# Attention on one core: row maxima in two buffers, and two operand loads issued earlier on the SyncE queue

**Profiler page.** One profiled execution on the slowest core, in us unless ns is written; L12 is line 12 of the kernel. 1 busy time (PEld: TensorE's weight loads), 2 busy tenths in 40 slices (PEclk: granted clock), 3 DMA queues, 4 the chain that ended last, 5 costly groups with the idle time before them and its releaser, 6 DMA issues. The chain is left out here.

```text
span 1183.1 us, 30904 instructions
## 1 busy us (share of the span) xinstructions
PE 1009.2 (85%) x10716; PEld 604.2 (51%) x10717; DVE 782.2 (66%) x1436; ACT 641.2 (54%) x1144; POOL 383.9 (32%) x542
## 2 busy tenths in 40 slices
PE   5488686999859899979789999999988599999696
PEld 2256576886434455536535554455545255554242
DVE  8844242453668899828767677677775788995345
ACT  4712242443536677753256767766656277777364
POOL 2154577665054555553030000000000155555011
PEclk9689697999878999989889999999999699999698
DMA  9588743542653333342000000000017233331002
GB/s 281 207 261 258 241 112 97 161 137 62 197 191 92 106 108 109 87 144 72 0 1 1 0 0 1 0 0 0 0 59 261 82 88 108 109 111 46 1 1 71
DMA packets 166612, 114.18 MB, mean 97 GB/s; under 512 B 15732, under 2 KB 160383, under 8 KB 166547
## 3 DMA queue, kind: packets, MB, share of 16 engines
q1 hardware_dynamic: 161938, 104.40, 29.4%
q0 software_dynamic: 4608, 8.93, 2.2%
HBM read 77.04 MB, written 37.29 MB: 97 GB/s over the span
## 5 line engine op out<-in xcount | busy, mean ns | idle before, releaser
L1685 ACT ACTIVATE at_p<-banks 128x512 f32<-128x512 f32 x384 | 222.6, 597 | 93.6 <-PE banks L1559 89.9
L1701 DVE TENSOR_REDUCE at_mx<-banks 128x12 f32<-128x1536 f32 x128 | 224.2, 1758 | 44.5 <-PE banks L1544 41.8
L1499 POOL TENSOR_SCALAR_AFFINE_SELECT at_p<-at_p 128x512 f32<-128x512 f32 x256 | 159.3, 634 | 163.3 <-ACT at_p L1685 157.0
L1559 PE MATMUL banks<-at_qbl,at_kst 128*128 128x512 f16 x384 | 143.1, 391 | 1.5 <-ACT at_p L1685 1.5
L1491 POOL COPY at_va<-v_all 128x128 f32 (+1 forms) x64 | 16.8, 292 | 306.3 <-PEq L1518 306.3
L1970 PE MATMUL banks<-f_h_hi,w_hi_h 128*128 128x512 f16 x256 | 97.2, 380 | 6.0 <-DVE f_h L2113 3.2
L1971 PE MATMUL banks<-f_h_lo,w_hi_h 128*128 128x512 f16 x256 | 97.0, 379 | 0.0
L1972 PE MATMUL banks<-f_h_hi,w_lo_h 128*128 128x512 f16 x256 | 97.0, 379 | 0.0
L486 POOL DMA_INDIRECT expert_outs<-ex_x_lo,rows_back_to x80 | 80.0, 1000 | 43.3 <-issue 27.4
L475 POOL DMA_INDIRECT expert_rows<-xn_tok,slot x64 | 65.3, 1020 | 83.9 <-DVE slot L1040 42.6
L1572 PE MATMUL banks<-at_p,at_va 128*32 128x256 f32 x1024 | 81.4, 379 | 0.0
(11 more groups left out here) (417 smaller groups left out, 2333.2 us busy)
## 6 DMA issues: line engine op xcount, KB each, us to landing
xnT<-kernel_padded SPq DMA_DIRECT2D x8, 1024.0 KB, 7.6
at_qst<-at_q_stacked SPq DMA_DIRECT2D x32, 256.0 KB, 3.0
at_ksc<-at_k_stacked SPq DMA_DIRECT2D x32, 256.0 KB, 3.4
at_kst<-at_k_stacked SPq DMA_DIRECT2D x32, 256.0 KB, 2.9
at_qbl<-at_q_stacked SPq DMA_DIRECT2D x128, 64.0 KB, 2.0
expert_rows<-ex_h_sb SPq DMA_DIRECT2D x1, 5760.0 KB, 18.0
gate_up_then_rows<-expert_rows SPq DMA_DIRECT2D x20, 260.0 KB, 3.2
ssm_powers<-kernel_padded SPq DMA_DIRECT2D x4, 1024.0 KB, 6.4
```

Of the source, the lines that this page charges most:

```text
L1499: pool.affine_select(out=blk, in_=blk, compare_op=ALU.is_ge, fill=0.0, base=0, pattern=[[0, 4], [1, P]], channel_multiplier=-1).then_inc(p ...
L1559: pe.matmul(o, kst[m][:, g, kt * P:kt * P + P], qbl[m][:, g, :, qt * P:qt * P + P], start=True, stop=True).then_inc(t_mm, 1)
L1685: act.activation(dst, k.ps[:, turn_bank(old, g * 3 + n), :].rearrange("p (j q) -> p j q", j=4), ACT.Exp, scale=scale).then_inc(p_ready, 1)
L1701: dve.tensor_reduce(mx[:, :, g * 4:g * 4 + 4].rearrange("p n j -> p j n"), k.ps[:, score_banks(batch, g), 0:3 * P].rearrange("p j (n t) -> ...
```

**Timings so far.**

| | us |
|---|---|
| timed runs, median of 3 | 1184.08 |
| timed runs, lowest and highest | 1180.83, 1184.82 |
| profiled execution, span from first to last instruction | 1183.1 |
| the same execution: PE, DVE, ACT, POOL busy | 1009.2, 782.2, 641.2, 383.9 |

**Computes.**

```
q, k, v = split_heads(x @ Wq), split_heads(x @ Wk), split_heads(x @ Wv)
scores = einsum('bhqd,bhkd->bhqk', q, k)
scores = where(causal, -inf, scores)
attn = softmax(scores / sqrt(8))
out = einsum('bhqk,bhkd->bhqd', attn, v) -> (b, s, 128) @ Wo (+ bo in layer 1)
```

**Patch.** The maxima get two buffers, picked by the batch's second index. `neg` is gone: `turn_max` reads planes 0 and 1 of the batch's own buffer, plane 1 being overwritten in place with the minimum, so the copy of plane 0 is gone too. DVE's waits follow: the first reduction of a batch waits for the turn of the batch two before (`mt_mm`) and no longer for its own `neg_ready`, and the combination no longer waits for the turn of the batch before. On SP, `load_scores` of batches 2 and 3 moves from the head of steps 2 and 3 to steps 1 and 2, behind `load_k` and ahead of the wait for `m_copied`; its own wait, for the scores of batch 0 and of batch 1, goes with it. In the loop nothing moves.

```diff
-        mx = k.sb(f"{tag}_mx", [P, 3, HEADS], ctx=st)
-        neg = k.sb(f"{tag}_neg", [P, 2, HEADS], ctx=st)
+        mx = k.sb(f"{tag}_mx", [P, 2, 3, HEADS], ctx=st)
...
             def step(new, mid, old, done):
-                if new is not None and not (isinstance(new[0], int) and new[0] == 0):
+                if new is not None and not isinstance(new[0], int):
                     load_scores(new)
                 if mid is not None:
                     b = b_of(mid)
                     load_k(mid)
+                    if isinstance(b, int) and b < 2:
+                        load_scores((1, b))
                     sp.wait_ge(m_copied, b + 1)
...
-                    ins = pe.transpose(k.ps[0:HEADS, CT_B, qt * P:qt * P + P], neg[:, qt, :], k.ident[:])
+                    ins = pe.transpose(k.ps[0:HEADS, CT_B, qt * P:qt * P + P], mx[:, batch[1], qt, :], k.ident[:])
...
-                if g == 0 and not (isinstance(b, int) and b == 0):
-                    dve.wait_ge(neg_ready, b)
+                if g == 0 and not (isinstance(b, int) and b < 2):
+                    dve.wait_ge(mt_mm, b)
                 dve.wait_ge(s_mm, NG + 1 + b * NG + g + 1)
-                dve.tensor_reduce(mx[:, :, g * 4:g * 4 + 4].rearrange("p n j -> p j n"),
+                dve.tensor_reduce(mx[:, batch[1], :, g * 4:g * 4 + 4].rearrange("p n j -> p j n"),
...
                         dve.wait_ge(s_free, 1 + b * NG + NG)
-                        dve.wait_ge(mt_mm, b + 1)
-                        dve.tensor_copy(neg[:, 0, :], mx[:, 0, :])
-                        dve.tensor_tensor(neg[:, 1, :], mx[:, 1, :], mx[:, 2, :], ALU.min).then_inc(neg_ready, 1)
+                        second = mx[:, new[1], 1, :]
+                        dve.tensor_tensor(second, second, mx[:, new[1], 2, :], ALU.min).then_inc(neg_ready, 1)
```

**Outcome.** Change in run time: -0.50%.

15 runs of the changed kernel have a median of 1178.75 us (1175.15 to 1182.19), 15 of the kernel before, on the same chips, 1184.82 (1179.66 to 1190.47). The ratio is 0.9950 with a 95% interval of 0.9935 to 0.9966, thus 5.9 us less (3.9 to 7.7 by the interval).

What follows compares the result with a forecast made beforehand. PE was taken to bound the loops, with waits on loads in the opening steps. Terms 1.7 + 2.5 + 1.9 + 0.4 = 6.5 us off the 1183.1 span give 1176.6; with 1.0 added, 1177.5 us, range 1173.5 to 1181.5.

Steps and rivals of the forecast that it cites:

- Step 2, first attention, 1.7: Start of step 2, first attention: with batch 2 loaded earlier, the turn of the maxima comes 1.7 us earlier.
- the rest carried along: Forecast case, chance 0.63: both attentions' openings shorten and all later steps move earlier with them; own range 1175.5 to 1179.8 us.
- the low clock: Rival for the openings: PE stays at 1.2 GHz about 20 us longer, a step per attention; 1188 us, chance 0.04.
- Step 2, second attention, 2.5: Start of step 2, second attention: with batch 2 loaded earlier, the turn of the maxima comes 2.5 us earlier.
- The rival of the q loads: Step 2, both attentions: late q loads of batch 0 take over the wait; gain only 3.3 us, 1180.8 us, chance 0.09.
- Step 3, second attention, 1.9: Start of step 3, second attention: with batch 3 loaded in step 2, PE goes on 1.9 us earlier.
- Steps 4 to 6 carry the rest along: Steps 4 to 6: their load chain has fixed length from a step's start, so it moves earlier, waits and all.
- the sign by which I would have called the forecast wrong: Steps 4 to 6: the forecast is wrong if their waits grow by what steps 2 and 3 lose.
- About one: Refill rival, steps 3 to 6: about one DMA delay in each now; two more cost 3.8 us, 1181.3 us, chance 0.14.
- The copy, 0.4: Loop steps of both attentions: dropping DVE's 32 copies wins 0.4 us in all.
- the rule's price: Loop: if the minimum contends with POOL's select as the copy did, the loop wins nothing and the sum is 0.4 smaller.
- the 1.5 us that it held to be the most: Loops of both attentions together: PE's idleness of 1.5 us, the upper bound on what removing the copy can win.

Runs made afterwards that it cites:

- e9: The changed kernel itself, run and profiled a second time: 1179.03 us against 1187.13 for the kernel before, ratio 0.9932.
- e6: The changed kernel plus matmuls nobody reads in steps 0, 1 and the start of step 2, to keep TensorE busy: 1179.28 us, ratio to before 0.9945.
- e7: The changed kernel with TensorE's waits for q loads and values moved behind the first scores and step 2's turn: 1179.97 us, ratio to before 0.9951.
- e3: The changed kernel with the minimum made by a reduction into a fourth plane instead of a tensor_tensor: 1181.61 us, ratio to before 0.9951.
- e4: The changed kernel with every batch's score loads issued one step early, ahead of the wait for m_copied: 1175.89 us, ratio to before 0.9909.
- e8: The changed kernel with the edits of e5, e6 and e7 together: 1166.66 us, ratio to before 0.9838.
- e11: e8 with the maxima part undone (single mx, copy to neg, DVE's old waits): 1168.93 us, ratio to before 0.9858.
- e1: The kernel before with only the two moved loads: 1183.75 us against 1187.67, ratio 0.9975.
- e2: The changed kernel without the moved loads, so only the maxima part: 1185.03 us against 1187.67 for the kernel before, ratio 0.9986.
- e12: e8 with the loads of batches 2 and 3 back at the heads of steps 2 and 3: 1176.37 us, ratio to before 0.9897.
- e5: As e4, but from step 3 on the score loads stand between the store of the maxima and the q loads: 1172.66 us, ratio to before 0.9893.

**Why the prediction was right, point by point.**

**The time** was forecast at 1177.5 us and came to 1178.75, faster as said, with the range holding it. (1176.6 + 1.0 is 1177.6; the sum was rounded down.) That it came so close is in part luck: the terms of steps 2 and 3 were larger than what the profiles show of them, and the runs show more than the profiles do.

**Step 2, first attention, 1.7.** Measured from the attention's first reduction, the turn stood at 356.82 - 340.75 = 16.07 us before and at 355.62 - 341.24 = 14.38 after: 1.69 earlier. The term was right for the turn and mis-sized for the step: interval 1 is 1.85 shorter, interval 2 is 1.17 longer, so 0.68 us is left (1.52 in e9). The prediction's "the rest carried along" failed here. It had the low clock as a rival of the other sign, from 20 us more at 1.2 GHz on; in fact 2.2 us more of it took a part of the term. The work moved forward into the time before the clock rises. In 16 such intervals of nine profiles (all without added matmuls and without a wait for `ksc` at the end of the step) the length follows the time at 1.2 GHz, from 10.24 us with 3.9 to 11.41 with 6.1, by 0.52 us for each; e9 has 4.2, and 10.57. In e6, where 1.00 is granted, interval 2 is 1.86 shorter.

**Step 2, second attention, 2.5.** The turn came 16.78 - 15.82 = 0.96 us earlier. The rival of the q loads came true in this attention alone: their store, issued at 926.01, took 3.6 us. e7 gives the cause: with the wait behind the turn, interval 1 loses the 1.9 us that the q loads had held. And in e3 and e4, whose order on TensorE is that of the change, this store took 1.8 us and interval 1 takes 7.34 and 7.39.

**Step 3, second attention, 1.9.** Interval 2 is 1.33 shorter, and the start of step 3 has no DMA wait. The mechanism is right, the size 0.6 too large. The clock fits that: step 2 had 4.4 us at 1.2 GHz where before it had 2.9, and 1.6 us more at 0.52 us each is 0.8 (an estimate from the 16 intervals above; no run isolates it here).

**Steps 4 to 6 carry the rest along.** In the first profile, yes: 32.84 against 32.88 and 32.00 against 32.56. In the second they were 1.8 us longer each, which is what intervals 1 and 2 had won: the sign by which I would have called the forecast wrong, in one of two profiles. The chain's length is not fixed, as I had written: it hangs on single landings. "About one" late DMA in each of these steps was too many for the stores: of the eight before, two took over 2 us (3.3 and 2.3). What I had not thought of is that the clock can fall again in mid attention. It did once in the first profile and three times in e9's, and a step that holds all of such a stretch, and no wait at its end, takes 11.09 to 11.15 us instead of 9.69. Before, it did not fall.

**The copy, 0.4.** Intervals 6 to 14 won 0.02 + 0.43 us, as taken; in e9 they won 0.54 and, through the step with the low clock, lost 1.01, so the agreement is in part luck. Two reasons stand behind it, and only one was in the prediction. The Trainium skill's rule (SBUF — State Buffer, "Who interferes with whom") holds: the minimum inherited the copy's wait for POOL's select, 378 ns where the earlier trace rows had 160, and a reduction in its place, which by the same section never contends on this chip, took 180 in e3. But the rule's price, no gain at all, is not what the runs show. The next reduction still begins 0.08 us earlier, and wherever the operand chain does not hold the step, it takes 9.69 instead of 9.77 us (e8 against e11). So the 0.1 us a step that the prediction worked out was right, and the 1.5 us that it held to be the most are what e8 wins over e11 in these intervals (0.73 in each attention). In the changed kernel most second steps are held by that chain (up to 9.96), which hides a good part of it. One reading was wrong without effect: the first scores of a step stand at 428.89 not for `scores_T` but for the last reduction (their weight load, at 428.88, waited 0.23 us for it).

**The other waits.** That SP had time for the two early issues is right: in step 2 of the first attention ACT's copy ends at 357.18 + 0.36 = 357.54, and the store is issued at 357.56. Nothing waits on `mt_mm` of two batches before.

**What stays open.** The terms of steps 2 and 3 add up to 6.1 us, and the two profiles show 2.8 and 3.6 of them; the runs show 5.9 and 8.1 for the whole change. How the change's own 5.9 us divide between loads and maxima is open too, as e1 and e2 each reach to about nothing. Single executions of either kernel spread over 6 to 12 us within a set, and two profiles are too few to say what the mean of steps 3 to 5 is. e12 is the cleaner measurement.

**What to carry to other kernels.**

Where a wait is removed, follow the queue to what comes next and ask whether that has a fixed time of its own: here the clock's rise and the landing of the q loads did not move with the work. A gain upstream counts only when the next stage that waits is freed as well: e6 and e7 won at most 0.6 us by themselves, and 6.5 together on top of e5. On a DMA queue put the small store that starts a chain ahead of the bulk loads that have a step to spare, and undo a part in the best version, where nothing covers it, to see its worth.

**What the runs showed of the hardware.**

**The clock can fall after a wait in mid attention, and need not.** From 386 to 388 us TensorE of the changed kernel was busy 0.37 of 2 us at 1.00, waiting for `ksc` (1.73 us); then the granted clock was 0.72 and 0.50, and back above 0.9 from 392 on. The traces show nine such falls in steps 3 to 6, each within 1.4 us of the end of a wait on a DMA of 1.5 to 2.3 us. But the wait alone does not decide it. In the kernel before, waits of 1.61 us (ending at 388.54) and 2.12 us (946.13) were followed by none; nor was the longest of all, 2.39 us in e7 (387.68):

```profile
386.00:388.00 2.00, 0.32 (x24) 0.33 (x24) 0.00 (x0) 0.00 (x0) 0.00 (x0) 1.00 0.49 138
...
390.00:392.00 2.00, 2.00 (x47) 1.36 (x46) 1.74 (x2) 1.68 (x3) 1.43 (x4) 1.00 0.02 5
```

So a wait there can cost more than its length (1.4 us more in the step that follows); what decides whether it does, no run isolates.

**A small store is late beside an instruction fetch.** DMA queues of the changed kernel, 926 to 930 us, where the DMA engines had almost nothing else to do:

```profile
q8 instruction: 1, 0.02, 1.5%
...
at_q_stacked<-at_mT SPq DMA_DIRECT2D x1, 8.0 KB, 3.6
```

In e5, e7 and e9 the store in the same place took 3.2, 3.0 and 3.5 us, each with one such packet that began between its issue and its landing. In e3 and e4 the packet began 0.3 us ahead of the issue, and the store took 1.8; before, it began 0.3 us behind the landing, and the store took 1.4, as in the loop, which fetches none. Over all traces but e4's, 329 stores of `mT` had no such packet in flight and took 1.8 us at most; 87 had one and took 1.4 to 4.1, half of them 2.2 or more. That the fetch is the cause is argued from this, not shown: no run moved it by itself.
